# Gated cross-attention and a 4-bit FFN: x and ctx also loaded turned, centred and added on VectorE

## The chip, the cores and the metric

The kernel runs on the 8 cores of one Trainium2 chip, each with one of the 8 batch rows and all of the weights; the cores don't talk to each other. The metric is the device time in microseconds of the slowest core. Profiles show one execution; their rows are in microseconds from the start of a core's span.

## What is computed

```python
def _L0_xattn_ref(key, value, query):
    sim = jnp.einsum('ncs,nds->ncd', key, query) * KC ** (-0.5)     # KC = 128
    sim = jax.nn.softmax(sim, axis=1)
    return jnp.einsum('ncd,nds->ncs', sim, value)
...
def _L0_ffn_ref(x, gate.., up.., down..):
    Wg, Wu, Wd = (_dequant(...) for gate, up, down)   # (4-bit word - zero) * scale[group]; 512x1376, 512x1376, 1376x512
    h = jax.nn.silu(xf @ Wg) * (xf @ Wu)
    return h @ Wd
...
x = x + jnp.tanh(g_xattn[0]) * _L0_xattn_ref(ctx, ctx, _layernorm(x))
x = x + jnp.tanh(g_ffn[0]) * _L0_ffn_ref(_layernorm(x), ...)
```

Per core, x and ctx are 128 rows by 512 columns of fp32. `_layernorm` takes off the row's mean and divides by its deviation.

## The kernel before

The program is written engine by engine, with semaphores by hand; the order in the source of each engine is its order of execution. It has three stages.

**Attention.** `ctx_order` and `x_order` are the two inputs, rows on partitions. TensorE warms up on the tile `warm` (L746), turns both inputs by fp32 transposes (L806, L812), and spreads ctx's negative row sums over all partitions (L809). ScalarE copies the spread sums and x's transposes out of PSUM; VectorE writes `ctxT` centred (L509). The score is four fp32 matmuls, which the trace counts as eight (L820). VectorE takes the negative maximum of the score (L523) and scales it by `score_scale`, which GpSimd makes from the variance; ScalarE makes the exponential (L632); VectorE normalises `probs` (L532).

**x2T.** The FFN wants x2, which is x plus the attention, turned and with its mean off. Into the PSUM tiles `x2T_ps` TensorE first puts the turned `x_c` (x with its mean off, made by ScalarE at L626) by matmuls with the identity (L825), then adds ctx_c by probs (L840); `ctx_c` is made by GpSimd. ScalarE and VectorE copy a half of x2T each. Between L825 and L840 TensorE turns the one-hot picks (L831) and the tables of scales 1 and 0 (`turn_tables`, L798), which GpSimd has placed in `to_turn`. Behind L840 come the first gather of scales (`gather`, L695: scales of a tile's groups are picked by a one-hot matmul into a ring of four PSUM banks), and the matmul L844 with rows on partitions, which VectorE makes into the residual x2 (L544).

**FFN.** 24 projections (`project(j)`, `jobs`) go through three column chunks: chunk 0 has 352 columns, 1 and 2 have 512. A job takes one 128-row tile of gate or up. Its weight is `(byte - 8) * scale`, where the byte comes from `words[c]`, unpacked in place by VectorE, and the scale from the gather's bank: by VectorE for jobs 0 to 15 and for the first seven down tiles (`weight(n)`, L433), and by ScalarE and GpSimd together for the others ("late"). A gather waits for the weights that free its banks. `form_hidden(c)` on VectorE makes silu(gate) * up from ScalarE's `gate_tanh(c)` in two steps, gated (L444) and hidden (L454 to L462); TensorE turns it (L753) and multiplies by the down weights (L771). The semaphores `w_formed`, `gathered`, `x2T_copied`, `hidden_made` count these steps. `turn_hidden(0)` waits for the fourth down weight.

All loads are issued by SP in one queue, in the order of the source: ctx_order, x_order, tables, words[0], zeros, words[1], words[2], down_words.

Of the kernel before, what the change touches and what calls it, by code (L numbers as in the profile page):

```python
# [28 lines left out]
CORES = 8  # L29
P = 128  # L30
# [60 lines left out]
WARM_UP = 14  # L91
# [14 lines left out]
def build_program():  # L106
# [6 lines left out]
    ctx_order_in = dram("ctx_order_in", [P, D], F32)  # L113
    tables_in = dram("tables_in", [P, C_COLS + I_COLS + S_COLS], I32)
# [5 lines left out]
    with ExitStack() as stack:  # L120
# [7 lines left out]
        x_c = sb("x_c", [P, D], F32)  # L128
# [5 lines left out]
        neg_sums = sb("neg_sums", [P, P], F32)  # L134
# [18 lines left out]
        ctxT, xT, x2T = (sb(n, [P, KT, P], F32) for n in ("ctxT", "xT", "x2T"))  # L153
        probs = sb("probs", [P, P], F32)
        x2 = sb("x2", [P, D], F32)
        stats = sb("stats", [P, 3, 6], F32)
        moments = sb("moments", [P, 3, 2], F32)
# [7 lines left out]
        warm = sb("warm", [P, 2 * P], BF16)  # L165
# [6 lines left out]
        half_pow, veps1, _, score_scale, neg_max, exp_bias, exp_sum, exp_inv, veps2, rstd2, tanh_scale, h_scale, neg_mean, ctx_sum, tanh_x = (  # L172
# [5 lines left out]
        xT_ps, ctxT_ps, neg_sums_ps = [psum[:, bank, 0:2 * P] for bank in (0, 4)], psum[:, 1], psum[:, 3, 0:P]  # L178
# [40 lines left out]
        def table_place(c, gu):  # L219
# [4 lines left out]
        (first_table, x_order_loaded, ctx_order_loaded, tables_loaded, zeros_loaded, down_loaded, stored,  # L224
         warm_made) = (sem(n) for n in (
             "first_table", "x_order_loaded", "ctx_order_loaded", "tables_loaded", "zeros_loaded",
             "down_loaded", "stored", "warm_made"))
# [12 lines left out]
        (stats_made, moments_made, ctx_centred, pool_ln1, pool_ln2, x_centred, neg_mean_made) = (sem(n) for n in (  # L240
            "stats_made", "moments_made", "ctx_centred", "pool_ln1", "pool_ln2", "x_centred", "neg_mean_made"))
        (x_turned, ctx_turned, sums_spread, spread_copied, xT_copied, ctxT_copied, scored, max_made, bias_made, exp_made, tanh_x_made, inv_made, probs_made, valued,
         x2_made, x2T_made, x2T_copied, tanhs_made) = (sem(n) for n in (
             "x_turned", "ctx_turned", "sums_spread", "spread_copied", "xT_copied", "ctxT_copied", "scored", "max_made", "bias_made", "exp_made", "tanh_x_made", "inv_made",
# [9 lines left out]
        def _(sp):  # L254
# [13 lines left out]
        def _(pool):  # L268
# [10 lines left out]


            pool.wait_ge(stats_made, 1)
            pool.tensor_scalar(ctx_c[:, :], ctx_order[:, :], float(D), ctx_sum, ALU.mult, ALU.add).then_inc(ctx_centred, 1)


            pool.wait_ge(moments_made, 1)
# [692 lines left out]
```

## Time and profile before

| what | us |
|---|---|
| device time, median of 3 (54.03 to 55.46) | 54.05 |
| the profiled execution | 54.09 |
| its span on the slowest core (core 6) | 52.6 |
| spans of the 8 cores | 51.9 to 52.6 |
| TensorE busy on core 6 | 47.4 (90%) |
| VectorE busy | 33.7 (64%) |
| ScalarE busy | 23.8 (45%) |
| GpSimd busy | 26.4 (50%) |

The span goes from the first to the last instruction of a core; the profiled time is longer by what lies around it. Busy shares of different engines overlap.

### The profile page before, as it was taken

What the parts mean: (1) busy time and instruction counts of PE and PEld (TensorE: products, weight loads), DVE (VectorE), ACT (ScalarE), POOL (GpSimd) and SP (SyncE); (2) the same over time, 40 slices, a digit from 0 to 9 for tenths busy, and PEclk for the clock granted to TensorE, in tenths of its full rate; (3) what the DMA queues carried; (4) which work ended last, traced back from release to release, by engine and by line L of the source; (5) the groups of instructions that cost most, each with busy time, mean ns of one, the idle gap of its engine ahead of it and who ended that gap; (6) DMA issues with size and microseconds to landing.
All of it is one profiled execution on the core that took longest, in us unless ns stands there. A gap on an engine that the chain in (4) does not pass through costs nothing.

```text
span 52.6 us, 970 instructions; the slowest of 8 cores (51.9 to 52.6 us)
## 1 busy us (share of the span) xinstructions
PE 47.4 (90%) x229; PEld 27.4 (52%) x229; DVE 33.7 (64%) x70; ACT 23.8 (45%) x47; POOL 26.4 (50%) x54
## 2 busy tenths in 40 slices
PE   0799978999999999999999999999999999999800
PEld 0579956773555653323332524416478888885500
DVE  0108198578979959799679798997997300134430
ACT  0900266666006391298989999953162040000000
POOL 3796219177797000003799999999997000000000
PEclk9999999999999999999999999999999999999999
DMA  0399699989510000000000000000000000000022
GB/s 0 26 351 172 108 290 356 315 231 330 224 37 0 0 0 0 0 0 0 12 0 0 0 0 0 0 0 0 0 0 0 0 12 0 0 0 0 0 100 100
DMA packets 1445, 3.50 MB, mean 67 GB/s; under 512 B 160, under 2 KB 672, under 8 KB 1312
## 3 DMA queue, kind: packets, MB, share of 16 engines
q1 hardware_dynamic: 1296, 3.31, 22.8%
q10 hardware_dynamic: 144, 0.13, 0.7%
q8 instruction: 2, 0.03, 0.2%
q14 instruction: 3, 0.02, 0.1%
HBM read 3.18 MB, written 0.26 MB: 66 GB/s over the span
## 4 chain that ended last, share of the span: by engine, by line
PE 87%; DVE 3%; issue 2%; ACT 2%; DVEq 0%; ACTq 0%
PE psum L721 34%; PE psum L771 19%; PE psum L746 6%; PE psum L716 5%; PE psum L695 4%; PE psum L753 3%; PE psum L840 2%; PE psum L825 2%; PE psum L844 2%; PE psum L691 2%; PE psum L798 2%; PE psum L806 2%; ACT x_c L626 1%; PE psum L788 1%; DVE ctxT L509 1%
## 5 line engine op out<-in xcount | busy, mean ns | idle before, releaser
L721 PE MATMUL psum<-w_gu,x2T 128*128 128x512 f32 (+1 forms) x40 | 18.9, 588 | 0.0
L771 PE MATMUL psum<-w_down,hiddenT 128*128 128x256 f32 (+1 forms) x44 | 10.4, 385 | 0.0
L721 PEld LDWEIGHTS psum<-w_gu,x2T 128*128 128x128 f32 x40 | 6.7, 189 | 7.0 <-issue 6.2
L433 DVE SCALAR_TENSOR_TENSOR w_gu<-words,psum 128x352 f32<-128x352 uint8 (+1 forms) x16 | 8.8, 599 | 1.6 <-PE psum L695 1.4
L351 POOL TENSOR_TENSOR w_gu<-late_words,w_gu 128x512 f32<-128x512 bf16 x8 | 9.8, 1262 | 0.0
L771 PEld LDWEIGHTS psum<-w_down,hiddenT 128*128 128x128 f32 x44 | 8.0, 189 | 1.5 <-issue 0.2
L594 ACT ACTIVATE w_gu<-psum 128x512 f32<-128x512 f32 x8 | 4.3, 595 | 3.8 <-PE psum L695 3.8
L604 ACT ACTIVATE late_words<-words 128x512 bf16<-128x512 uint8 x8 | 4.6, 644 | 0.0
L746 PE MATMUL psum<-warm 128*128 128x256 bf16 x14 | 3.1, 418 | 1.6 <-DVE warm L500 1.6
L433 DVE SCALAR_TENSOR_TENSOR w_down<-down_words,psum 128x512 f32<-128x512 uint8 x7 | 4.4, 684 | 0.2 <-DVE down_words L411 0.2
L351 POOL TENSOR_TENSOR w_down<-late_words,w_down 128x512 f32<-128x512 bf16 x4 | 4.4, 1125 | 0.0
L339 POOL TENSOR_SCALAR small<-moments 128x1 f32<-128x1 f32 x1 | 0.2, 235 | 7.5 <-DVE moments L366 7.5
L617 ACT ACTIVATE hiddenT<-psum 128x512 f32<-128x512 f32 (+1 forms) x3 | 1.7, 562 | 4.6 <-PE psum L753 4.6
L474 DVE COPY down_sums<-psum 128x60 f32<-128x60 f32 x1 | 0.2, 220 | 4.7 <-PE psum L771 4.7
L746 PEld LDWEIGHTS psum<-warm 128*128 128x128 bf16 x14 | 2.0, 145 | 2.3 <-issue 1.6
L716 PE MATMUL psum<-w_gu,x2T 128*128 128x360 f32 x8 | 3.1, 473 | 0.0
L411 DVE TENSOR_SCALAR down_words<-down_words,tables 128x512 int32<-128x512 int32 (+1 forms) x3 | 3.1, 1045 | 0.0
L589 ACT ACTIVATE table<-psum 128x512 bf16<-128x512 bf16 x3 | 1.8, 594 | 2.8 <-PE psum L798 2.8
L462 DVE SCALAR_TENSOR_TENSOR hidden<-gated,small,psum 128x512 f32<-128x512 f32 x2 | 2.3, 1146 | 0.6 <-DVE gated L444 0.6
L612 ACT ACTIVATE tanh_g<-psum,small 128x512 f32<-128x512 f32 (+1 forms) x3 | 2.0, 661 | 1.3 <-PE psum L721 1.3
L695 PE MATMUL psum<-table,pick_gu 32*128 32x512 bf16 (+1 forms) x24 | 2.5, 361 | 0.0
L695 PEld LDWEIGHTS psum<-table,pick_gu 32*128 32x128 bf16 x24 | 0.6, 91 | 3.4 <-issue 3.3
(109 smaller groups left out, 66.3 us busy)
## 6 DMA issues: line engine op xcount, KB each, us to landing
words<-words_in SPq DMA_DIRECT2D x2, 512.0 KB, 9.0
down_words<-down_in SPq DMA_DIRECT2D x1, 1024.0 KB, 11.4
words<-words_in SPq DMA_DIRECT2D x1, 352.0 KB, 6.1
ctx_order<-ctx_order_in SPq DMA_DIRECT2D x1, 256.0 KB, 2.9
x_order<-x_order_in SPq DMA_DIRECT2D x1, 256.0 KB, 3.2
tables<-tables_in SPq DMA_DIRECT2D x1, 132.0 KB, 3.0
out<-y SPq DMA_DIRECT2D x1, 128.0 KB, 1.8
out<-y ACTq DMA_DIRECT2D x1, 128.0 KB, 1.8
```

The source lines that it names most:

```text
L351: pool.tensor_tensor(tile, late_words[:, n, :], tile, ALU.mult).then_inc(late_formed, 1)
L411: dve.tensor_scalar(tile, tile, ints[:, shift:shift + 1], ints[:, I_NIBBLES:I_NIBBLES + 1], ALU.logical_shift_right, ALU.bitwise_and).then ...
L433: dve.scalar_tensor_tensor(out=tile, in0=source.bitcast(U8).rearrange("p (n t) -> p n t", t=4)[:, :, byte], scalar=-CENTRE, in1=scale, op0 ...
L462: dve.scalar_tensor_tensor(out=hidden[:, FIRST_DOWN[c]:FIRST_DOWN[c] + KT, :].rearrange("p t (h r) -> p t h r", h=2), in0=gate.rearrange(o ...
L594: act.activation(to, gather_bank(gather_of(c, gu, t)), ACT.Copy).then_inc(scales_copied, 1)
L604: act.activation(late_words[:, late_of(c, gu, t), :], source.bitcast(U8).rearrange("p (n t) -> p n t", t=4)[:, :, byte], ACT.Copy, bias=-C ...
L612: act.activation(tanh_g[:, c % 2, 0:WIDTH[c]], psum[:, acc_bank(c, 0), 0:WIDTH[c]], ACT.Tanh, scale=tanh_scale).then_inc(tanh_made, 1)
L695: pe.matmul(gather_bank(n)[:, 0:WIDTH[c]], pick_gu[rows, t, :], table[rows, slot, 0:WIDTH[c]], start=True, stop=True, tile_position=(rows. ...
L716: mm = pe.matmul(psum[:, acc_bank(c, gu), 0:SHORT + 2 * GI], x2T[:, t, :], w_gu[c][:, gu, t, :], start=(t == 0), stop=(t == KT - 1), skip_ ...
L721: mm = pe.matmul(psum[:, acc_bank(c, gu), 0:WIDTH[c]], x2T[:, t, :], w_gu[c][:, gu, t, 0:WIDTH[c]], start=(t == 0), stop=(c > 0 and t == K ...
L746: pe.matmul(psum[:, 4, 0:2 * P], warm[:, 0:P], warm[:, :], start=True, stop=True)
L771: mm = pe.matmul(down_ps[half], hiddenT[:, i, :], w_down[:, i, columns], start=(i == 0), stop=(i == DT - 1), skip_group_check=True)
```

## The change

x and ctx come in a second time, turned by the host: `turned_in[half]` holds column tiles 2*half and 2*half+1 of both, 256 KB each. SP's queue becomes x_order, turned 0, turned 1, tables, ctx_order, zeros, words[0], and then as before. The transposes of x and ctx and their copies are gone. The means of x (from the statistics of x_order) are spread over the partitions by one matmul with the identity; VectorE takes them off the turned x (`xT_c`) and later adds `xT_c` to the values in PSUM to make x2T, both halves. ctx is used as it is in the score; its row sums are made by four one-column matmuls behind the score, copied with a minus sign by ScalarE, and used by GpSimd for `ctx_c`, later than before. GpSimd also takes the two `scale_part` splits from VectorE. The warm-up is 17 matmuls on a constant, and filler matmuls stand behind the spread and behind ctx's sum. The L844 matmul is cut into two halves, `turn_tables((0,))` stands behind the x2T matmuls, the second gather behind table 2, VectorE's residual ahead of weights 4 to 7, and `form_hidden(0)` ahead of the unpacking of the down words.

```diff
-WARM_UP = 14
+WARM_UP = 17
+FILL = (2, 4)
...
+    turned_in = [dram(f"turned{half}_in", [P, 2, 2, P], F32) for half in range(2)]
...
+        def ctxT(t):
+            return turned[:, t // 2, 1, t % 2, :]
...
         def _(sp):
+            sp.dma_start(x_order[:, :], x_order_in).then_inc(x_order_loaded, 16)
+            sp.dma_start(turned[:, 0, :, :, :], turned_in[0]).then_inc(turned0_loaded, 16)
+            sp.dma_start(turned[:, 1, :, :, :], turned_in[1]).then_inc(turned1_loaded, 16)
+            sp.dma_start(tables[:, 0:C_COLS + I_COLS + S_COLS], tables_in).then_inc(tables_loaded, 16)
             sp.dma_start(ctx_order[:, :], ctx_order_in).then_inc(ctx_order_loaded, 16)
-            sp.dma_start(x_order[:, :], x_order_in).then_inc(x_order_loaded, 16)
-            sp.dma_start(tables[:, 0:C_COLS + I_COLS + S_COLS], tables_in).then_inc(tables_loaded, 16)
+            sp.dma_start(z_words[:, :], zeros_in).then_inc(zeros_loaded, 16)
             sp.dma_start(words[0][:, :, :], words_in[0]).then_inc(words_loaded[0], 16)
-            sp.dma_start(z_words[:, :], zeros_in).then_inc(zeros_loaded, 16)
...
+            pool.wait_ge(tables_loaded, 16)
+            for n in range(1, PARTS):
+                if n > 1:
+                    pool.wait_ge(parts_made, n - 1)
+                pool.tensor_tensor(scale_parts[:, n, :], scale_parts[:, n - 1, :], high_half(scale_parts[:, n - 1, :]), ALU.subtract).then_inc(parts_made, 1)
+
+
+            pool.wait_ge(ctx_order_loaded, 16)
+            pool.wait_ge(ctx_sum_copied, 1)
+            pool.tensor_scalar(ctx_c[:, :], ctx_order[:, :], float(D), ctx_sum, ALU.mult, ALU.add).then_inc(ctx_centred, 1)
...
             dve.wait_ge(x_order_loaded, 16)
-            dve.bn_stats(stats[:, 1, :], x_order[:, :]).then_inc(stats_made, 1)
-            dve.wait_ge(ctx_turned, 1)
-            dve.wait_ge(spread_copied, 1)
+            ln_stats(0, x_order[:, :])
+            dve.wait_ge(means_spread, 1)
             for half in range(2):
...
+                dve.wait_ge((turned0_loaded, turned1_loaded)[half], 16)
+                dve.tensor_tensor(xT_c[:, 2 * half:2 * half + 2, :], turned[:, half, 0, :, :],
+                                  means_ps.unsqueeze(1).broadcast_to([P, 2, P]), ALU.subtract).then_inc(x_centred, 1)
+            for n in range(3):
+                group_step(n)
...
-            dve.wait_ge(x2T_made, 1)
-            dve.tensor_copy(x2T[:, 2:4, :], x2T_ps[1].rearrange("p (t m) -> p t m", t=2)).then_inc(x2T_copied, 1)
-            for n in range(4):
+            for half in range(2):
+                dve.wait_ge(x2T_made, half + 1)
+                dve.tensor_tensor(x2T[:, 2 * half:2 * half + 2, :], x2T_ps[half].rearrange("p (t m) -> p t m", t=2),
+                                  xT_c[:, 2 * half:2 * half + 2, :], ALU.add).then_inc(x2T_copied, 1)
+            for n in range(2):
                 weight(n)
             down_one_hots()
...
+            form_hidden(0)
             unpack(flat(down_words[:, 2:4, :]), down_loaded)
-            form_hidden(0)
...
-            act.wait_ge(sums_spread, 1)
-            act.activation(neg_sums[:, :], neg_sums_ps, ACT.Copy).then_inc(spread_copied, 1)
-            for half in range(2):
-                act.wait_ge(x_turned, half + 1)
-                act.activation(xT[:, 2 * half:2 * half + 2, :], xT_ps[half].rearrange("p (t m) -> p t m", t=2), ACT.Copy).then_inc(xT_copied, 1)
-            act.wait_ge(neg_mean_made, 1)
-            act.activation(x_c[:, :], x_order[:, :], ACT.Identity, bias=neg_mean).then_inc(x_centred, 1)
+            act.wait_ge(ctx_summed, 1)
+            act.activation(ctx_sum, ctx_sum_ps, ACT.Copy, scale=-1.0).then_inc(ctx_sum_copied, 1)
             act.wait_ge(tables_loaded, 16)
...
+            pe.wait_ge(moments_made, 1)
+            pe.matmul(means_ps, moments[:, 0, 0:1].broadcast_to([P, P]), ident[:, :], start=True, stop=True).then_inc(means_spread, 1)
+            keep_busy(FILL[0])
+
             for t in range(KT):
...
+                mm = pe.matmul(score_ps, xT_c[:, t, :], ctxT(t), start=(t == 0), stop=(t == KT - 1))
+            mm.then_inc(scored, 1)
             for t in range(KT):
...
+                mm = pe.matmul(ctx_sum_ps, ctxT(t), nc.const_aps.tensor(1.0, [P, 1], F32), start=(t == 0), stop=(t == KT - 1))
+            mm.then_inc(ctx_summed, 1)
+            keep_busy(FILL[1])
...
             turn_tables((1,))
-            pe.wait_ge(exp_made, 1)
-            turn_tables((0,))
             pe.wait_ge(ctx_centred, 1)
             pe.wait_ge(probs_made, 1)
...
+            turn_tables((0,))
             gather(0, RING)
...
+            residual(0)
             pe.wait_ge(x2T_copied, 2)
...
             for j in range(GU_JOBS):
                 project(j)
+                if j == 0:
+                    residual(1)
```

How the rows stand on the engines follows at three places. First ScalarE, from its start to the tables' copies; `small` holds the one-column values, among them ctx's sum. Before:

```order
2 L621 ACTIVATE neg_sums<-psum 128x128 [waits sums_spread]
3 L624 ACTIVATE xT<-psum 128x256 [waits x_turned] x2
4 L626 ACTIVATE x_c<-x_order,small 128x512 [waits neg_mean_made]
5 L628 ACTIVATE tanhs<-tables 128x2 [waits tables_loaded]
6 L630 ACTIVATE small<-tanhs 128x1 [waits tanhs_made]
7 L632 ACTIVATE probs,small<-psum,small 128x128 [waits bias_made]
8 L634 ACTIVATE pick_gu<-psum 128x512 [waits hot_turned]
9 L589 ACTIVATE table<-psum 128x512 [waits table1_turned]
10 L637 ACTIVATE x2T<-psum 128x256 [waits x2T_made]
```

Now:

```order
2 L615 ACTIVATE small<-psum 128x1 [waits ctx_summed]
3 L617 ACTIVATE tanhs<-tables 128x2 [waits tables_loaded]
4 L619 ACTIVATE small<-tanhs 128x1 [waits tanhs_made]
5 L621 ACTIVATE probs,small<-psum,small 128x128 [waits bias_made]
6 L623 ACTIVATE pick_gu<-psum 128x512 [waits hot_turned]
7 L583 ACTIVATE table<-psum 128x512 [waits table1_turned]
```

The four copies and x_c ahead of the tanhs are replaced by one copy of ctx's sum, and the copy of x2T is gone. Second TensorE, from the one-hot picks over x2T (psum<-probs,ctx_c) to the first two projections (psum<-w_gu,x2T). Before:

```order
14 L831 MATMUL psum<-ident_b,hot_gu 64x128 [waits ident_b_made,hot_made]
16 L798 MATMUL psum<-ident_b,to_turn 128x128 [waits scales_placed]
18 L798 MATMUL psum<-ident_b,to_turn 128x128 [waits exp_made,scales_placed]
20 L840 MATMUL psum<-probs,ctx_c 128x128 [waits ctx_centred,probs_made]
22 L695 MATMUL psum<-table,pick_gu 128x352 [waits pick_copied,table1_copied]
24 L844 MATMUL psum<-ctx_order,probs 128x512
25 L716 MATMUL psum<-w_gu,x2T 128x360 [waits x2T_copied,w_formed,hot_sum_made]
26 L721 MATMUL psum<-w_gu,x2T 128x352 [waits w_formed]
```

Now:

```order
8 L804 MATMUL psum<-const-float32-1.0,turned 128x1 x4
9 L733 MATMUL psum<-const-bfloat16-1.0 128x256 x4
10 L812 MATMUL psum<-ident_b,hot_gu 64x128 [waits ident_b_made,hot_made]
12 L785 MATMUL psum<-ident_b,to_turn 128x128 [waits scales_placed]
14 L819 MATMUL psum<-probs,ctx_c 128x128 [waits ctx_centred,probs_made]
16 L785 MATMUL psum<-ident_b,to_turn 128x128 [waits scales_placed]
18 L682 MATMUL psum<-table,pick_gu 128x352 [waits pick_copied,table1_copied]
20 L827 MATMUL psum<-ctx_order,probs 128x256
21 L703 MATMUL psum<-w_gu,x2T 128x360 [waits x2T_copied,w_formed,hot_sum_made]
22 L827 MATMUL psum<-ctx_order,probs 128x256
23 L708 MATMUL psum<-w_gu,x2T 128x352 [waits w_formed]
```

The second table's transposes moved behind x2T, and half of the 512-column matmul behind the first projection. Third VectorE, around the hidden of chunk 0. Before:

```order
39 L433 SCALAR_TENSOR_TENSOR w_gu<-words,psum 128x512 [waits gathered] x2
40 L411 TENSOR_SCALAR down_words<-down_words,tables 128x1024 [waits down_loaded]
41 L444 SCALAR_TENSOR_TENSOR gated<-tanh_g,psum 128x352 [waits tanh_made]
42 L454 SCALAR_TENSOR_TENSOR hidden<-gated,small,psum 128x256 [waits gated_made,projected,pool_ln2,hidden_cleared]
43 L457 SCALAR_TENSOR_TENSOR hidden<-gated,small,psum 128x96
44 L411 TENSOR_SCALAR down_words<-down_words,tables 128x512 [waits down_loaded] x2
45 L433 SCALAR_TENSOR_TENSOR w_down<-down_words,psum 128x512 [waits unpacked,gathered]
```

Now:

```order
35 L436 SCALAR_TENSOR_TENSOR w_gu<-words,psum 128x512 [waits gathered] x2
36 L447 SCALAR_TENSOR_TENSOR gated<-tanh_g,psum 128x352 [waits tanh_made]
37 L457 SCALAR_TENSOR_TENSOR hidden<-gated,small,psum 128x256 [waits gated_made,projected,pool_ln2,hidden_cleared]
38 L460 SCALAR_TENSOR_TENSOR hidden<-gated,small,psum 128x96
39 L414 TENSOR_SCALAR down_words<-down_words,tables 128x1024 [waits down_loaded]
40 L414 TENSOR_SCALAR down_words<-down_words,tables 128x512 [waits down_loaded] x2
41 L436 SCALAR_TENSOR_TENSOR w_down<-down_words,psum 128x512 [waits unpacked,gathered]
```

The first unpacking of the down words moved from ahead of gated to behind hidden.

## Rows read from the trace of the kernel before

**Rows 1.** The page: GB/s that core 6's DMA moved, 40 equal slices of 1.3 us.

```profile
GB/s 0 26 351 172 108 290 356 315 231 330 224 37 0 0 0 0 0 0 0 12 0 0 0 0 0 0 0 0 0 0 0 0 12 0 0 0 0 0 100 100
```

**Rows 2.** The cores: span and mean granted TensorE clock.

```profile
core 5: 52.5 us, clock 1.000
core 6: 52.6 us, clock 1.000
```

**Rows 3.** Chain of waits of core 6: start, us, what.

```profile
8.58 1.13 PE psum L825 x8
...
10.12 0.55 PE psum L798 x8
...
10.80 1.13 PE psum L840 x8
11.93 0.40 PE psum L695 x4
12.34 1.05 PE psum L844 x2
```

**Rows 4.** Timeline of core 6, TensorE: start, us, engine, line, operation.

```profile
5.40 0.64 PE L809 MATMUL psum<-ident,small 128*128 128x128 f32 x2
...
5.82 1.01 PE L812 MATMUL psum<-ident,x_order 128*128 128x128 f32 x4
...
7.16 0.97 PEld L820 LDWEIGHTS psum<-ctxT,xT 128*128 128x128 f32 x8 [0.68 <-issue]
...
7.19 1.13 PE L820 MATMUL psum<-ctxT,xT 128*128 128x128 f32 x8 [0.35 <-DVE ctxT L509]
```

**Rows 5.** Timeline of core 6, VectorE.

```profile
4.03 0.69 DVE L503 TENSOR_REDUCE small<-ctx_order 128x1 f32<-128x512 f32 x1 [2.57 <-DMA ctx_order<-ctx_order_in]
...
6.51 0.76 DVE L509 SCALAR_TENSOR_TENSOR ctxT<-psum,neg_sums 128x256 f32<-128x256 f32 x2 [1.05 <-ACT neg_sums L621]
...
23.13 0.69 DVE L364 BATCH_NORM_STATS2 stats<-x 128x6 f32<-128x512 f32 x1
23.92 0.18 DVE L366 BATCH_NORM_AGGREGATE moments<-stats 128x2 f32<-128x6 f32 x1
```

**Rows 6.** Timeline of core 6, ScalarE.

```profile
8.34 0.19 ACT L628 ACTIVATE tanhs<-tables 128x2 f32<-128x2 f32 x1
8.62 0.20 ACT L630 ACTIVATE small<-tanhs 128x1 f32<-128x1 f32 x1
9.32 0.46 ACT L632 ACTIVATE probs<-psum,small 128x128 f32<-128x128 f32 x1 [0.50 <-DVE small L526]
```

**Rows 7.** Timeline of core 6, GpSimd.

```profile
4.91 0.69 POOL L282 TENSOR_SCALAR ctx_c<-ctx_order,small 128x512 f32<-128x512 f32 x1 [0.49 <-DVE small L503]
...
8.57 0.36 POOL L296 COPY to_turn<-tables 128x36 bf16<-128x36 bf16 x2
```

**Rows 8.** Timeline of core 5: VectorE's first operation, TensorE's score and x2T.

```profile
4.96 0.69 DVE L503 TENSOR_REDUCE small<-ctx_order 128x1 f32<-128x512 f32 x1 [3.50 <-DMA ctx_order<-ctx_order_in]
...
7.31 1.13 PE L820 MATMUL psum<-ctxT,xT 128*128 128x128 f32 x8 [0.62 <-ACT xT L624]
...
10.79 0.46 PE L840 MATMUL psum<-probs,ctx_c 128*128 128x128 f32 x2
```

**Rows 9.** Timeline of core 6 around the hidden of chunk 0, by engine.

```profile
27.68 0.56 ACT L612 ACTIVATE tanh_g<-psum,small 128x352 f32<-128x352 f32 x1
...
27.85 0.96 DVE L411 TENSOR_SCALAR down_words<-down_words,tables 128x1024 int32<-128x1024 int32 x1
28.74 0.51 DVE L444 SCALAR_TENSOR_TENSOR gated<-tanh_g,psum 128x352 f32<-128x352 f32 x1
...
32.73 2.48 DVE L433 SCALAR_TENSOR_TENSOR w_down<-down_words,psum 128x512 f32<-128x512 uint8 x4 [0.18 <-DVE down_words L411]
...
34.92 0.39 PE L691 MATMUL psum<-table,pick_down 32*128 32x512 bf16 x3
```

**Rows 10.** Landing of the two loads issued at L261, core 6.

```profile
DMA to landing us min/median/max: 8.7/9.0/9.4
```

More of the change, by code:

```diff
@@ L546, in _ @@
                                      op0=ALU.mult, op1=ALU.add).then_inc(x2_made, 1)
+            for n in range(4, 8):
+                weight(n)
             unpack(flat(words[1]), words_loaded[1])
@@ L555, in _ @@
             dve.wait_ge(x2_made, 1)
-            ln_stats(2, x2[:, :])
+            ln_stats(1, x2[:, :])
             sum_split(1)
@@ L839, in _, with residual @@
             for t in range(KT):
-                mm = pe.matmul(x2T_ps[t // 2][:, t % 2 * P:(t % 2 + 1) * P], ctx_c[:, t * P:(t + 1) * P], probs[:, :], start=False, stop=True,
-                               skip_group_check=True)
-            mm.then_inc(x2T_made, 1)
+                mm = pe.matmul(x2T_ps[t // 2][:, t % 2 * P:(t % 2 + 1) * P], ctx_c[:, t * P:(t + 1) * P], probs[:, :], start=True, stop=True)
+                if t % 2 == 1:
+                    mm.then_inc(x2T_made, 1)
+            turn_tables((0,))
             gather(0, RING)
-            pe.matmul(x2_ps, probs[:, :], ctx_order[:, :], start=True, stop=True).then_inc(valued, 1)
+            def residual(half):
+                pe.matmul(x2_ps[:, half * HALF:(half + 1) * HALF], probs[:, :], ctx_order[:, half * HALF:(half + 1) * HALF],
+                          start=True, stop=True).then_inc(valued, 1)
+            residual(0)
             pe.wait_ge(x2T_copied, 2)
@@ L859, in _ @@
                     turn_tables((2,))
+                if j in GATHERS_BEHIND:
+                    first = RING * (GATHERS_BEHIND.index(j) + 1)
+                    gather(first, min(first + RING, len(picked)))
                 if j == 4:
@@ L973, with turned @@
     order = rows_of(np.arange(D)).T.reshape(-1)
-    ins = [{"x_order_in": np.ascontiguousarray(x[b][:, order]),
-            "ctx_order_in": np.ascontiguousarray(ctx[b][:, order]), **shared} for b in range(CORES)]
+    def turned(rows):
+        return np.ascontiguousarray(rows[:, order].T.reshape(KT, P, P).transpose(1, 0, 2))
+    ins = [{"x_order_in": np.ascontiguousarray(x[b][:, order]), "ctx_order_in": np.ascontiguousarray(ctx[b][:, order]),
+            **{f"turned{half}_in": np.stack([turned(a[b])[:, 2 * half:2 * half + 2] for a in (x, ctx)], axis=1) for half in range(2)},
+            **shared} for b in range(CORES)]
     r = run_bass_kernel_spmd(build_program(), ins, core_ids=list(range(CORES)))
```

94 lines of the change are left out of this document (24 added, 70 removed).

## The prediction

> **What bounds the kernel now.** I began with the cores, since the time is that of the slowest: core 6 spans 52.6 us and core 5 has 52.5 [rows 2]. The execution took 54.09 us, so 1.49 us lie around the span; the median is 54.05, and sums against 54.09 hold for it too. The chain of waits of core 6 [rows 3] says what binds: it stays on TensorE almost throughout. I call T0 the start of the matmuls x2T (ctx_c by probs, L840). On core 6 T0 is 10.80 and the span ends 41.8 us later; on core 5 it is 10.79 and 41.7 us are left [rows 2, 3, 8]. Behind T0 TensorE runs without a gap, so two things move the end: T0, and work or stalls put on TensorE behind it. The change cuts into the way to T0.
>
> On core 6 that way is: ctx_order has landed and VectorE starts at 4.03 [rows 5]; transposes, copies and the score matmuls end at 7.19 + 1.13 = 8.32 [rows 4]; the exponential starts 1.00 later at 9.32 [rows 6]; T0 follows 1.48 later. Call the end of the score S. On core 5 the first load is late (VectorE starts at 4.96), S is 7.31 + 1.13 = 8.44 and T0 2.35 later [rows 8].
>
> **The way to the score.** Removed are eight fp32 transposes, three copies by ScalarE, two centring steps by VectorE, the spread of ctx's sum and the eight x_c matmuls of 1.13 us [rows 3]. In their place, from the landing of x_order (now first in SP's queue, where ctx_order was, so I give it its landing): statistics and their aggregation, 23.13 to 23.92 + 0.18, so 0.97 [rows 5]; a handover, about 0.1; the spread of the means, an fp32 128x128 pair, 0.64 on core 6 at L809 [rows 4]; handover; two subtractions of 128x256 from PSUM and SBUF, priced as the pair at L509, 0.76 [rows 5]; handover; then the second half of the score, since the first runs beside the second subtraction: half of 1.13, 0.57 [rows 4]. That is 0.97 + 0.64 + 0.76 + 0.57 + three handovers of 0.1 = 3.24. The new S on core 6 is 4.03 + 3.24 = 7.3, 1.0 earlier. On core 5, whose TensorE was already at the fast pace there, the spread costs about 0.15 to 0.2 less: 4.96 + 3.1 = 8.05, only 0.4 earlier. The gain on core 6 is larger because its transposes ran at the slow level of the clock: four at L812 take 1.01 us, while eight matmuls of the same size at L820 take 1.13 [rows 4].
>
> The warm-up (17 instead of 14, on a constant, with no memset ahead) and the filler of 2 and 4 end before what they precede is ready; I cost them at nothing, and what hides them is the wait for the statistics and for the one-hots. If the clock comes no sooner, this cover is gone; that is a rival below.
>
> **From the score to T0.** Here the change adds a wait. ctx's sum is now made on TensorE, behind the score, by four fp32 matmuls with the turned ctx as weights and one column; ScalarE's first job is to copy it, and tanhs, tanh_x and the exponential are queued behind this wait. The trace has no one-column fp32 matmul. Below, it costs its columns alone, almost nothing; above, its weight loads, and eight of that size at L820 keep the loader 0.97 us [rows 4]. I take 0.9, since the weights are what is large here, and it overlaps the score's tail by about 0.05. The copy starts about 0.92 behind S; tanhs follow 0.11 later, as one small instruction behind another; from tanhs to tanh_x is 8.62 - 8.34 = 0.28 [rows 6]; the exponential can start 0.11 after that: S + 1.42. Before it started at S + 1.00 on core 6 and at S + 2.35 - 1.48 = S + 0.87 on core 5. So the added wait gives back 0.42 or 0.55. Core 6: exponential at 8.72, T0 at 10.20, 0.60 earlier. Core 5: 9.47 and 10.95, 0.16 later than now.
>
> The Trainium skill would have it otherwise. "TensorE: Matmul & The Clock Gate", Back-to-back issue gap, lists moving sizes from 1 to 64 columns at about 60 cycles per matmul, which for eight is near 0.2 us; its LDWEIGHTS section says that a weight load goes by its columns, whatever the rows. By the first the sum below would be some 0.55 us lower.
>
> **What else could hold T0.** GpSimd now makes ctx_c (0.69) after that copy, behind two scale splits moved over from VectorE, and the two short table copies (0.36) come behind ctx_c [rows 7]. ctx_c would run from S + 1.2 to 1.9, the copies to 2.3, table 1 is turned by TensorE in 0.28 (half of 0.55, [rows 3]) to S + 2.65. T0 is S + 2.90, so the cover is 0.25 and I cost it at nothing. VectorE loses two splits and gains nothing ahead of the max; its index steps wait for tables, now fourth in the queue behind 768 KB instead of 512.
>
> **Behind T0.** Three edits. (1) turn_tables((0,)) moves from ahead of T0, where it was covered by the softmax, to behind the x2T matmuls: + 0.28, on TensorE's path. (2) The residual matmul, 1.05 [rows 3], is cut into halves, one of them behind the first projection; the total is the same. The second copy of x2T goes to VectorE with an added read of xT_c: both are done 1.7 after T0, and the first weight 2.15 after it; TensorE comes to the first projection at T0 + 1.13 + 0.28 + 0.40 + 0.53 = T0 + 2.3 [rows 3]. Covered, barely; VectorE has the residual's add between its weights instead of an idle stretch, and reaches weight 8 within 0.1 of where it did. (3) form_hidden(0) goes ahead of the unpacking of the down words. Before, VectorE used the time until the tanh of ScalarE (27.68 + 0.56 = 28.24) for the unpacking (27.85, 0.96 us) and started gated at 28.74 [rows 9]. Now it stands at this wait, starts at about 28.31, 0.43 earlier, and has the unpacking's 0.9 still to do: the down weights, whose four take from 32.73 to 35.21, come 0.46 later. TensorE's gather at 34.92 needs the third and the turning of hidden behind it the fourth; their slack was 0.2 to 0.3, so TensorE stalls 0.27. What is queued behind that wait is all of VectorE; who waits is TensorE.
>
> **Sum.** Core 6: -0.60 + 0.28 + 0.27 = -0.05. Core 5: +0.16 + 0.28 + 0.27 = +0.71, so 53.2 us of span: a core whose first load is late is the slowest after the change, while before its lateness was hidden by others' slow transposes. 53.2 + 1.49 gives **54.7 us**, 1.2% above.
>
> **The queue of loads.** Both halves of turned add 512 KB ahead of words[0], whose place by bytes becomes that of words[1] now. The rate in the busy slices is 290 to 356 GB/s, with 231 in one [rows 1]; at 300 that is 1.7 us. On core 6 the quicker of the two L261 loads took 8.7 us to land [rows 10]; issued at 3.37, words[1] was there at 12.07. VectorE needs words[0] at T0 + 0.1, some 10.3 to 11.0. In the forecast it comes by then. The Trainium skill ("DMA: Bandwidth & Descriptors", Where 436 GB/s comes from) puts a core's share of its memory at about 358 GB/s; by that it would be 1.4 us, and the sum is unchanged. The trace's best slice, 356, agrees with it.
>
> **Rivals.**
> A. The one-column matmuls are cheap, so the exponential waits for VectorE's max as now. For: nothing but one column moves. Against: every fp32 weight load at L820 is as long as its matmul. T0 is 0.55 earlier than forecast: 54.15.
> B. The whole gain stands: A holds, no core has a late first load, and neither the table nor form_hidden costs. On core 6 T0 is then 7.15 + 2.48 = 9.63 and the end 1.17 earlier: 52.9, just over 2% faster. Against it is that (1) is plain work on a full TensorE.
> C. Slower, by words[0] landing late. If it lands at 12.07 as in [rows 10], unpacking and the first weight at some 0.62 each (2.48 for four, [rows 9]) and the two x2T steps at 0.76 put the first projection at 14.07 where the chain now has it at 12.34 + 1.05 = 13.39 behind the whole residual; half of the residual, 0.53, comes on top: + 1.21, with (3) + 1.48: 55.6. From a landing at about 11.6 on the slowest core it decides the sign by more than 2%. For: 512 KB more stand ahead of it in one queue, whose L261 loads landed 8.7 and 9.4 us after issue. Against: the other cores need not be as late as core 6.
> D. TensorE is still at the slow level in the score and ctx's sum, since it idles between the spread and the first half. At the pace of L812 eight score matmuls cost 0.9 more and the sum's loads 0.3: on core 6 -0.05 + 1.2 = 1.15 more, 55.2. On core 6 the fast pace came only between L812 and L820.
>
> **How the numbers follow.** Forecast 0.42, A 0.20, B 0.08, C 0.20, D 0.10. A measurement of this kernel tells about 2% from no change, so 53.0 and 55.1 are the bounds. Faster: B, 0.08. Slower: C and a part of D, 0.23. Same: 0.69. The range leaves out B and the far end of C: 53.5 to 55.8. The forecast's own is 54.3 to 55.1.
>
> **What would show it.** Each step has its place: the score ends 0.4 to 1.0 earlier; ScalarE's first wait is for ctx's sum and the exponential starts about 1.4 behind the score; TensorE idles ahead of T0 instead of running x_c; table 0 stands between x2T and the gather; VectorE waits for tanh ahead of gated, and TensorE has a gap at the gather of the last down weights; span less T0 is 42.3. Wrong would be a T0 held by the index steps (tables late) or by turned's second half, a gap ahead of the first projection (words[0]), or TensorE waiting for VectorE in the first eight projections.

## The result and the profile after

The changed kernel takes 59.17 us (median of 4 runs, 58.87 to 60.79) against 54.14 us (54.03 to 55.46) for the kernel before on the same chip: a ratio of 1.092, 95% interval [1.082, 1.102], so slower by 9%. The forecast was 54.7 with a range to 55.8.

The profiled execution took 60.79 us. Its slowest core, 6, spans 59.3 us; core 1 spans 54.1, and the other six lie between 56.5 and 57.6. It is 1.6 us above the median; the other executions have slowest spans of 57.3 to 57.7 and, like it, some cores at a granted clock of 0.93 to 0.97, which the kernel before does not show, so the lowered clock belongs to the effect. Two questions are in these spans: why seven cores are 2.4 us and more behind core 1, and why even core 1 is 1.5 us slower than the slowest core before [rows 2].

First the chain of waits of core 6, the kernel after (start, us, what; it answers to [rows 3]):

```profile
1.06 3.63 DMA x_order<-x_order_in
4.79 0.70 DVE stats L376
...
5.91 0.78 PE psum L791 x2
...
7.42 2.04 PE psum L801 x8
9.47 1.51 PE psum L804 x8
...
12.05 0.37 POOL to_turn L308 x2
...
13.15 1.99 PE psum L819 x8
...
17.41 1.20 PE psum L703 x2
...
33.51 0.57 ACT tanh_g L606
...
35.99 3.47 DVE down_words L414 x3
```

L791 is the spread of the means, L801 the score, L804 ctx's sum, L819 the x2T matmuls, whose start I called T0. The chain no longer stays on TensorE: it goes over the statistics and the spread at the start and over VectorE at 34 us. And the matmuls are slow. The eight score matmuls take 2.04 us where eight of the same shape took 1.13 [rows 4]; so do the x2T matmuls, and the first projection's pair takes 1.20. The last idle time in front of them is seen in TensorE's timeline. Core 6 and then core 1, both of the kernel after (start, us, line, operation, [idle before, what ended it]):

```profile
5.91 0.77 PE L791 MATMUL psum<-ident,moments 128*128 128x128 f32 x2 [1.03 <-DVE moments L378]
...
7.42 2.04 PE L801 MATMUL psum<-turned,xT_c 128*128 128x128 f32 x8 [0.32 <-DVE xT_c L508]
9.26 1.71 PE L804 MATMUL psum<-const-float32-1.0,turned 128*128 128x1 f32 x8
...
13.09 2.04 PE L819 MATMUL psum<-probs,ctx_c 128*128 128x128 f32 x8
```

```profile
5.28 0.63 PE L791 MATMUL psum<-ident,moments 128*128 128x128 f32 x2 [0.40 <-DVE moments L378]
...
6.65 1.30 PE L801 MATMUL psum<-turned,xT_c 128*128 128x128 f32 x8 [0.52 <-DVE xT_c L508]
7.79 0.95 PE L804 MATMUL psum<-const-float32-1.0,turned 128*128 128x1 f32 x8
...
10.80 1.13 PE L819 MATMUL psum<-probs,ctx_c 128*128 128x128 f32 x8
```

The same instructions at two paces: 2.04 against 1.30 for the score, 1.71 against 0.95 for ctx's sum, 2.04 against 1.13 for the x2T matmuls; T0 is 13.09 and 10.80. Core 1 alone kept the fast pace from the score to the x2T matmuls. On core 2, whose record shows the clock change, four windows of the kernel after and one of the kernel before (window and its length; busy us and count of TensorE's matmuls, its weight loads, VectorE, ScalarE and GpSimd; granted clock PEclk, DMA share, GB/s):

```profile
6.50:7.50 1.00, 0.68 (x4) 0.52 (x4) 0.28 (x1) 0.00 (x0) 0.00 (x0) 1.00 1.00 250
7.78:9.50 1.72, 1.72 (x9) 1.72 (x9) 0.84 (x4) 0.00 (x0) 0.85 (x2) 0.50 0.94 304
12.60:14.60 2.00, 2.00 (x11) 1.94 (x11) 1.11 (x3) 0.61 (x2) 1.77 (x5) 0.50 1.03 334
14.70:17.00 2.30, 2.20 (x14) 1.18 (x12) 2.15 (x5) 0.60 (x1) 1.82 (x7) 1.00 0.30 125
```

```profile
7.78:9.50 1.72, 1.56 (x14) 1.40 (x13) 1.46 (x7) 1.13 (x4) 1.23 (x4) 1.00 0.98 302
```

So the core had the 2.4 GHz level, lost it between the halves of the score, and worked at 1.2 GHz through ctx's sum and the x2T matmuls; in the kernel before it has the full clock at the same time. What TensorE did ahead of the fall, core 2, after:

```profile
5.37 0.46 PE L791 MATMUL psum<-ident,moments 128*128 128x128 f32 x2 [0.67 <-DVE moments L378]
...
6.57 0.68 PE L801 MATMUL psum<-turned,xT_c 128*128 128x128 f32 x4 [0.52 <-DVE xT_c L508]
7.78 1.19 PE L801 MATMUL psum<-turned,xT_c 128*128 128x128 f32 x4 [0.53 <-DVE xT_c L508]
```

Three gaps of 0.67, 0.52 and 0.53. Core 6's windows show PEclk 1.00 throughout, although its matmuls run at half pace until about 20 us; there the durations are to be believed, not the record.

**The 6.7 us of core 6** (59.3 less 52.6 [rows 2]), against the forecast's terms for that core. T0 was forecast at 10.20 and came at 13.09. Three pieces give 2.92: the first load, now x_order, landed 0.76 later than ctx_order did in [rows 5] (VectorE starts at 4.79); from there the score ends 4.67 later, at 9.46, where 3.24 was forecast, + 1.43; from the score to T0 are 3.63 instead of 2.90, + 0.73. Behind T0, the stretch to the transpose of the sums (L717 after, L730 before) takes 12.82 us against 9.37; of these 3.45, core 1 at the fast pace shows 0.54, the rest is pace. TensorE then stalls 0.95 for the first down weight. -0.60 (the forecast's gain) + 2.92 + 0.54 + 2.9 + 0.95 = 6.7.

**The stall.** VectorE, core 6, after (it answers to [rows 9]), then TensorE there:

```profile
34.17 0.52 DVE L447 SCALAR_TENSOR_TENSOR gated<-tanh_g,psum 128x352 f32<-128x352 f32 x1 [0.41 <-ACT tanh_g L606]
...
35.91 3.54 DVE L414 TENSOR_SCALAR down_words<-down_words,tables 128x1024 int32<-128x1024 int32 x3
```

```profile
41.66 0.39 PE L678 MATMUL psum<-table,pick_down 32*128 32x512 bf16 x3 [0.95 <-DVE w_down L436]
```

VectorE stands 0.41 at tanh, as forecast, and all three unpackings now lie behind it, in front of the first down weight.

### The profile page after: what moved, and what is told of

The parts are those of the page before. It is cut to its first block, busy times and chain, and to the rows that moved or that the text cites. A ratio compares the mean times of both kernels' runs of the same rounds, so it can differ in the third digit from the quotient of the medians.

```text
span 59.3 us, 964 instructions; the slowest of 8 cores (54.1 to 59.3 us)
## 1 busy us (share of the span) xinstructions
PE 53.0 (89%) x232; PEld 31.3 (53%) x232; DVE 33.9 (57%) x66; ACT 22.0 (37%) x43; POOL 27.2 (46%) x56
## 4 chain that ended last, share of the span: by engine, by line
PE 66%; DVE 13%; issue 7%; DMA 6%; ACT 2%; POOL 1%; DVEq 1%; ACTq 0%; POOLq 0%
PE psum L708 18%; PE psum L758 17%; DMA x_order<-x_order_in 6%; DVE down_words L414 6%; PE psum L703 5%; PE psum L682 4%; PE psum L801 3%; PE psum L827 3%; PE psum L819 3%; PE psum L804 3%; PE psum L740 2%; DVE w_down L436 2%; PE psum L785 2%; PE psum L791 1%; DVE stats L376 1%
## 5 line engine op out<-in xcount | busy, mean ns | idle before, releaser
L733 PE MATMUL psum<-const-bfloat16-1.0 128*128 128x256 bf16 x23 | 5.4, 417 | 1.1 <-PEq L108 1.1
L733 PEld LDWEIGHTS psum<-const-bfloat16-1.0 128*128 128x128 bf16 x23 | 3.3, 152 | 2.2 <-issue 1.1
L703 PE MATMUL psum<-w_gu,x2T 128*128 128x360 f32 x8 | 3.8, 564 | 0.0
L376 DVE BATCH_NORM_STATS2 stats<-x_order 128x6 f32<-128x512 f32 x1 | 0.7, 694 | 4.8 <-DMA x_order<-x_order_in 4.8
```

The costliest lines, as they stand in the source:

```text
L703: mm = pe.matmul(psum[:, acc_bank(c, gu), 0:SHORT + 2 * GI], x2T[:, t, :], w_gu[c][:, gu, t, :], start=(t == 0), stop=(t == KT - 1), skip_ ...
L733: pe.matmul(psum[:, 4, 0:2 * P], nc.const_aps.tensor(1.0, [P, P], BF16), nc.const_aps.tensor(1.0, [P, 2 * P], BF16), start=True, stop=True)
```

## The experiments

Each has its median and range, and its ratio to the kernel before, run on the same chip. Where a kernel follows from another, its median is read against that of the other; the kernels ran on three chips, on which the kernel before took 54.31, 54.08 and 54.2 us, so differences of 0.2 us between them say nothing.

**Is it the clock? Both gaps filled.** After, with

```diff
-WARM_UP = 17
-FILL = (2, 4)
+WARM_UP = 22
+FILL = (8, 8)
```

> The changed kernel with 22 warm-up matmuls instead of 17 and fillers of 8 and 8 instead of 2 and 4. Theory of the clock: TensorE stands idle 1.0 us ahead of the spread of the means and again ahead of the score, so most cores run at the slow level (0.50 granted where recorded) from the score to 14 or 20 us. With the idle filled, the score's eight matmuls take 1.13 instead of 2.04 us and x2T 1.13 instead of 2.04, on most cores, and the time falls by 2.5 to 4 us to 55 to 56.5. Rival (the loads): the score waits for the late half of turned, so fillers change nothing or add what they cost, up to 1 us: 59 to 60.

Measured: 56.54 us (56.44 to 56.76), ratio 1.043 [1.037, 1.050]; 2.6 us less than after, by work that computes nothing, at the low end of the 2.5 to 4 expected. TensorE of core 2:

```profile
7.41 1.05 PE L801 MATMUL psum<-turned,xT_c 128*128 128x128 f32 x8
8.30 0.95 PE L804 MATMUL psum<-const-float32-1.0,turned 128*128 128x1 f32 x8
...
11.38 1.13 PE L819 MATMUL psum<-probs,ctx_c 128*128 128x128 f32 x8
```

Every core has T0 between 10.78 and 11.74 (12.55 to 13.16 on seven in after) and spans of 53.9 to 54.9. This shows that the clock is the largest part of the loss, 2.6 us of 5.0.

**Which gap?** The fillers alone (WARM_UP stays 17, FILL (8, 8)), and the warm-up alone (WARM_UP 22, FILL stays (2, 4)):

> The changed kernel with its warm-up of 17 and the fillers of 8 and 8 (the idle time ahead of the spread of the means stays, the later ones are filled). If the idle ahead of the score is what loses the clock: 56.5 to 57, as with both filled. If the idle ahead of the spread is: 58 to 59.2, most cores still slow in x2T.

> The kernel after, with WARM_UP 22 in place of 17 and the fillers between the halves left as they are (2, 4). With after (59.2), fillers alone (57.6) and both (56.5) it fills a square. Theory 1, the gap ahead of the spread of the means is where TensorE loses its fast level: the five more warm-up transposes alone keep it, most cores start the x2T matmuls at 11 to 12 us, and the time is 56.5 to 57.0. Theory 2, either gap alone is enough to lose it: 57.5 to 58.5, with the score matmuls at 1.5 to 2.0 us on some cores. Theory 3, the level is lost between the halves whatever stands ahead: 58.8 to 59.5.

Measured: fillers alone 57.64 us (56.5 to 57.8; in three of four executions one core is some 1 us behind the rest, in the fourth none), warm-up alone 57.9 us (57.74 to 59.26), ratio 1.067 [1.061, 1.074]. With after at 59.2 and both at 56.5 that is a square: 1.5 for the one, 1.3 for the other, 2.6 together. On the medians neither gap alone is the cause. How much the gap ahead of the spread costs rests on whether one core falls behind: the execution with fillers alone in which none did took 56.5, as with both. With the warm-up only, the level lasts through the score, which the expectation had slow, and is lost ahead of the x2T matmuls on half the cores. TensorE of core 4, warm-up only:

```profile
8.71 0.68 PE L801 MATMUL psum<-turned,xT_c 128*128 128x128 f32 x4 [1.53 <-DVE xT_c L508]
...
11.77 0.59 PE L785 MATMUL psum<-ident_b,to_turn 128*128 128x128 bf16 x4 [0.72 <-POOL to_turn L308]
12.29 2.05 PE L819 MATMUL psum<-probs,ctx_c 128*128 128x128 f32 x8
```

With the fillers only it is late to come: core 4's gap of 0.83 ahead of the spread is followed by a score of 1.92, then a ctx sum of 1.23 and x2T matmuls of 1.13.

**Does the kernel before hang on its warm-up too?** Before, with WARM_UP 6 in place of 14:

> The kernel before with a warm-up of 6 matmuls instead of 14, so that TensorE idles about 1 us or more ahead of the first transposes; no load and no order is changed. Theory of the clock: the fast pace comes later or is lost, x2T runs at the slow pace on several cores, and the time grows by 2 to 4 us to 56 to 58. Rival (the clock follows the loads or other work, not the gap): within 0.7 us of 54.1.

Measured: 54.83 us (54.61 to 55.03), ratio 1.010 [1.002, 1.019]. My 56 to 58 was missed. TensorE of core 2:

```profile
4.41 1.09 PE L806 MATMUL psum<-ident,ctx_order 128*128 128x128 f32 x4 [1.36 <-DMA ctx_order<-ctx_order_in]
...
7.12 2.05 PE L820 MATMUL psum<-ctxT,xT 128*128 128x128 f32 x8 [0.30 <-DVE ctxT L509]
8.96 1.91 PE L825 MATMUL psum<-ident,x_c 128*128 128x128 f32 x8
```

After a gap of 1.36 it is at half pace longer (x_c matmuls 1.91 for 1.13), yet the fast level comes with the work and then stays: the one-hots, the tables and the x2T matmuls follow without a gap. I read from this that the work which the change removes was also what kept TensorE occupied; no run takes that work off and leaves the loads as they were, so this is argued and not shown. The kernel before loses 0.5 us to a poor warm-up; the kernel after loses 1.1 to 1.5 to either of its gaps, by the medians above.

**form_hidden(0) put back** behind the first unpacking, in after, where it stood before:

```diff
-            form_hidden(0)
             unpack(flat(down_words[:, 2:4, :]), down_loaded)
+            form_hidden(0)
```

> The changed kernel with form_hidden(0) put back behind the unpacking of the first down words. Theory of the stall: in the changed kernel TensorE stands 0.95 us at the gather of the last down weights, because VectorE first waits for the tanh and then unpacks; undone, that gap is gone or under 0.2 us and the time is 0.7 to 0.95 us lower than the changed kernel's 59.2, about 58.3. Rival (the clock explains everything, the stall is its echo): the gap stays, time unchanged.

Measured: 58.43 us (57.82 to 59.56), ratio 1.078 [1.068, 1.088]; 0.74 less than after; the intervals of the two ratios overlap, and the next pair shows the same difference with less scatter. The wait of TensorE at L678 is gone from its list of waits, so the stall came from this one moved line. Why it was 0.95 and not 0.27, VectorE's unpackings by their forms show (busy, mean ns; after, then this kernel, core 6):

```profile
L414 DVE TENSOR_SCALAR down_words<-down_words,tables 128x512 int32<-128x512 int32 x2 | 2.7, 1380 | 0.0
```

```profile
L414 DVE TENSOR_SCALAR down_words<-down_words,tables 128x512 int32<-128x512 int32 x2 | 2.1, 1088 | 0.0
```

The two small unpackings are 0.3 us longer each where form_hidden(0) stands ahead of all three: 0.6 that I hadn't counted, on top of the 0.3. What makes them longer wasn't taken apart.

**Both repairs together**, the fuller fillers and form_hidden(0) back:

> Both edits of the first two: fillers (22, 8 and 8) and form_hidden(0) back behind the unpacking. If clock and stall are separate causes their gains add: 56.5 less 0.75 to 0.95 gives 55.6 to 55.8, and the kernel is then 1.3 to 1.5 us behind the one before, all of it from late loads, the queue behind ctx's sum and table 0. Rival (the stall only mattered with a slow clock): 56.3 or more.

Measured: 55.87 us (55.66 to 56.72), ratio 1.031 [1.027, 1.035]: 0.67 below the kernel with both gaps filled and form_hidden(0) moved. The two losses add. The level is not safe yet. In the profiled execution, the slowest of the four with 56.72, core 6 stands between the halves of the score, because turned's second half is late, and has lost the level at the x2T matmuls:

```profile
8.46 0.68 PE L801 MATMUL psum<-turned,xT_c 128*128 128x128 f32 x4 [1.40 <-DVE xT_c L508]
...
12.06 2.05 PE L819 MATMUL psum<-probs,ctx_c 128*128 128x128 f32 x8
```

Core 4 stands 1.52 at the same place and keeps it (x2T in 1.13). So late loads can reach the time by way of the clock as well.

**The table behind x2T.** The same kernel with table 0 alone ahead of the x2T matmuls again:

```diff
             turn_tables((1,))
+            pe.wait_ge(exp_made, 1)
+            turn_tables((0,))
...
-            turn_tables((0,))
             gather(0, RING)
```

> The kernel with the fuller clock cover and form_hidden(0) put back (it measured 55.9 us), with table 0 alone turned ahead of the x2T matmuls, as the kernel before has it. The prediction charged this move 0.28 us. Theory 1, it costs that: 55.5 to 55.7. Theory 2, TensorE waits there for GpSimd's copy of the table's words in both orders and the move costs nothing, or table 0 ahead even delays the x2T matmuls: 55.8 to 56.1.

Measured: 55.89 us (55.47 to 56.39), ratio 1.028 [1.022, 1.035]: no difference, the second theory. GpSimd holds the tables. TensorE and GpSimd of core 4:

```profile
11.75 0.67 PE L785 MATMUL psum<-ident_b,to_turn 128*128 128x128 bf16 x8 [0.58 <-POOL to_turn L308]
```

```profile
10.60 0.69 POOL L301 TENSOR_SCALAR ctx_c<-ctx_order,small 128x512 f32<-128x512 f32 x1 [0.73 <-DMA ctx_order<-ctx_order_in]
11.24 0.36 POOL L308 COPY to_turn<-tables 128x36 bf16<-128x36 bf16 x2
```

The copies come behind ctx_c, ctx_c behind ctx's sum, and TensorE waits 0.58 for them ahead of the tables. The tables turned ahead of T0 then push T0 back. Behind T0 the move saves 0.14 of the span less T0 (42.04 for 42.18, the mean of the cores at the fast pace), not 0.28.

**The queues shortened too.** That kernel with table 0 ahead, and besides ctx_c behind the two short table copies on GpSimd and the copy of ctx's sum behind tanhs and tanh_x on ScalarE (the waits move with them):

```diff
-            pool.tensor_scalar(ctx_c[:, :], ctx_order[:, :], float(D), ctx_sum, ALU.mult, ALU.add).then_inc(ctx_centred, 1)
...
                              high_half3(scale_parts[:, :, 0:LONG_COLS]).rearrange("p c (u g) -> p u c g", g=GI)).then_inc(scales_placed, 1)
...
+            pool.tensor_scalar(ctx_c[:, :], ctx_order[:, :], float(D), ctx_sum, ALU.mult, ALU.add).then_inc(ctx_centred, 1)
...
-            act.wait_ge(ctx_summed, 1)
-            act.activation(ctx_sum, ctx_sum_ps, ACT.Copy, scale=-1.0).then_inc(ctx_sum_copied, 1)
             act.wait_ge(tables_loaded, 16)
...
             act.activation(tanh_x, tanhs[:, 0:1], ACT.Copy, scale=1.0 / D).then_inc(tanh_x_made, 1)
+            act.wait_ge(ctx_summed, 1)
+            act.activation(ctx_sum, ctx_sum_ps, ACT.Copy, scale=-1.0).then_inc(ctx_sum_copied, 1)
```

> e5 with three orders changed: ScalarE makes tanhs and tanh_x ahead of the copy of ctx's sum, GpSimd makes ctx_c behind the table copies instead of ahead, and table 0 is turned ahead of x2T again. Theory of the queues: the exponential starts 0.3 to 0.4 us earlier, and table 0's 0.25 us leaves TensorE's path: 0.5 to 0.7 us less than e5, 55.0 to 55.3. Rival (late loads hold T0: the index steps, and behind them max and the exponential, wait for tables at about 8.2): only table 0 counts, 0.2 to 0.3 less.

Measured: 55.28 us (54.85 to 55.39), ratio 1.020 [1.015, 1.024]: 0.6 less. It is the best version with the turned loads, and still slower than before. What is left starts with a transfer. The chain of its slowest core, 4, and TensorE there:

```profile
1.96 6.10 DMA turned<-turned_in
8.15 0.43 DVE xT_c L508
...
8.72 0.68 PE psum L801 x4
```

```profile
6.78 0.68 PE L801 MATMUL psum<-turned,xT_c 128*128 128x128 f32 x4
8.72 0.68 PE L801 MATMUL psum<-turned,xT_c 128*128 128x128 f32 x4 [1.26 <-DVE xT_c L508]
```

The second half of turned lands at 8.06, and the score stands 1.26 us for it. T0 is 11.86 here and 10.63 on the quickest core; before, T0 is 10.1 to 10.8. Not all that is left lies ahead of T0: span less T0 is 42.0 to 42.1 and was 41.7 to 41.8. On core 4 TensorE comes to the first projection 2.34 behind T0 and waits a little there, and the second projection starts 3.45 behind T0, where before it was 3.03 (core 6):

```profile
14.20 0.84 PE L703 MATMUL psum<-w_gu,x2T 128*128 128x360 f32 x2 [0.18 <-issue]
```

**Can the queue be mended?** First, in the kernel with both repairs, the tables' load and the second half of turned change places:

> e5 with tables and the second half of turned swapped in SP's queue. Theory of place in the queue: what stands third is served while packets take long (4.4 to 6.5 us); tables (132 KB) lands at 5.5 to 7 instead of 8.2, the half of turned at 7.5 to 8.3 instead of 7.1 to 7.9. The score then ends 0.3 to 0.5 later, but VectorE's index steps no longer stand ahead of the max: within 0.3 us of e5. Rival (it is turned's own layout that is slow): turned's half still takes 5.1 to 5.9 from its issue and tables is as late as before.

Measured: 56.52 us (55.82 to 56.84), ratio 1.036 [1.030, 1.042], against 1.031 [1.027, 1.035] without the swap: no gain, and the intervals overlap, so that it is slower isn't settled. On core 2 the second half lands at 8.18, and VectorE makes the index steps behind it in its order, so early tables help nobody:

```profile
8.28 0.42 DVE L508 TENSOR_TENSOR xT_c<-turned,psum 128x256 f32<-128x256 f32 x1 [2.22 <-DMA turned<-turned_in]
8.62 0.17 DVE L385 SCALAR_TENSOR_TENSOR index<-tables 128x20 f32<-128x20 int32 x1
```

Second, in the version with the shorter queues, both turned loads are issued from ScalarE's queue:

> The kernel with the fuller clock cover, form_hidden(0) put back and the three shorter waits (it measured 55.3 us), with the two turned loads issued from ScalarE's queue at the program's start, no longer from SyncE's third and fourth place. Theory 1, the place in SyncE's queue sets the landing of the second half: each load issued on SyncE starts some 0.1 us or more behind the last, so two issues fewer bring x, the tables and the second half earlier, xT_c's second half ends 0.3 to 0.8 us earlier, and the time falls to 54.5 to 55.0. Theory 2, the 16 DMA engines are the limit between 4 and 7 us, whichever queue feeds them: the second half lands where it did, 55.1 to 55.5. A third way: the turned loads now take bandwidth from x, the moments end later, the spread means with them, and it goes to 55.8 or more.

Measured: 57.5 us (57.28 to 60.38), ratio 1.061 [1.053, 1.068], 2.2 us more; the third way of the expectation, and more of it than I had put. I take it that x_order no longer has the DMA engines to itself at the start; what the trace shows is that it lands later. The chain of core 7, the slowest:

```profile
1.07 5.13 DMA x_order<-x_order_in
...
9.29 1.71 PE psum L801 x8
```

x_order takes 5.13 us there and 3.3 to 4.9 on the others, where it took 2.7 to 3.5 in the version with the shorter queues; the spread comes later, and where x_order is late the score runs at the slow pace again (1.71 here). Spans are 52.7 to 55.7.

**The loads alone.** The kernel before, with the two turned loads ahead of the tables and nothing that uses them:

```diff
             sp.dma_start(x_order[:, :], x_order_in).then_inc(x_order_loaded, 16)
+            for half in range(2):
+                sp.dma_start(turned[:, half, :, :, :], turned_in[half]).then_inc(turned_loaded, 16)
             sp.dma_start(tables[:, 0:C_COLS + I_COLS + S_COLS], tables_in).then_inc(tables_loaded, 16)
```

> The kernel before with the two turned loads added to SP's queue behind x_order and ahead of tables; nothing waits for them but the end. Theory of the loads: 512 KB in front delay tables and words[0] by 1.7 to 2.5 us each, tables land at 7 to 8 us (behind what VectorE's index steps need at 7.5) and words[0] at 10 to 11, so T0 (start of the x2T matmuls) moves by 0.3 to 1.0 us and the time by as much, 54.4 to 55.2. If loads also cost the clock, more than 56. Rival: hidden, 54.1.

Measured: 55.5 us profiled, and 57.08, 58.73 and 59.01 in other executions. In the profiled one every core has the fast pace in the x2T matmuls, and T0 is at 11.62 to 12.25, on the slowest core 1.4 later than before and more than the 0.3 to 1.0 expected. Its chain, on core 5, goes over the tables:

```profile
2.90 6.26 DMA tables<-tables_in
9.36 0.13 DVE tables L411
```

In that place the 512 KB alone cost 1.4 us of T0. The other three executions have two to four cores each at a mean granted clock of 0.94 to 0.97, scattered over the chip; in seven executions of the kernel before on that chip no core is below 0.987. The expectation had said that more than 56 would mean that loads cost the clock. That they can, without any work taken off TensorE, is what these times suggest; there is no trace of one of them, so what TensorE waited for there stays open.

## Why the prediction was wrong

**What bounds: right.** T0 and what stands on TensorE behind it do set the end. In the kernels whose clock holds, the span less T0 is 41.9 to 42.3 with form_hidden(0) back (43.2 on one core of the version with ScalarE's queue, where words[0] is late) and 43.1 to 43.4 without; forecast was 42.0 for all but form_hidden. But of the 0.45 between 42.18 and the 41.73 of before table 0 is only 0.14; the other 0.3 is work and a wait at the first two projections, a stretch that I had called "covered, barely".

**The failed step: the fillers "at nothing".** I wrote that what hides them is the wait for the statistics, asked only whether the fillers themselves cost time, and never priced what they are there for. Rival D had the mechanism (idle time between the spread and the first half) but 0.10 of the chance, and a price of 1.2 that ended at T0; on core 6 the slow pace holds 0.91 of the 1.43 (the score in 2.04 for 1.13), the 0.73 and the 2.9 behind T0, some 4.5. The rows were in my hands: [rows 4] shows a TensorE with one gap, 0.35, from the transposes to the score, and I took that work out without asking what the clock would do between the fewer, shorter pieces. On the median the experiments put this part at 2.6 us of 5.0. Whether the level was lost because work was taken away, or because the later loads opened gaps, they don't separate: the wait for turned's second half is one of the gaps on five of the eight cores (0.20 to 1.25 us), and the kernel with the loads alone was above 57 us in three of its four executions.

**The way to the score.** On core 6 the statistics took 0.99 as forecast (0.97), the spread 0.77 (0.64). On core 1, at the fast pace, the score ended 3.80 after VectorE's start (4.15 to 6.65 + 1.30), where 3.24 was forecast. Of the 0.56, 0.20 is a wait for turned's second half; the rest is small excess at the spread, the subtractions and the last matmuls. On five other cores of this kernel that half landed at 7.1 to 7.9. VectorE, core 1, after:

```profile
4.15 0.69 DVE L376 BATCH_NORM_STATS2 stats<-x_order 128x6 f32<-128x512 f32 x1 [4.15 <-DMA x_order<-x_order_in]
...
6.70 0.42 DVE L508 TENSOR_TENSOR xT_c<-turned,psum 128x256 f32<-128x256 f32 x1 [0.20 <-DMA turned<-turned_in]
```

**The ctx sum: right in size.** Eight one-column matmuls took 0.95 us in the timeline at the fast pace (0.80 to the next line's start) and 1.71 at the slow one; I took 0.9. So one column does not make these matmuls cheap, and rival A falls. The Trainium skill ("TensorE: Matmul & The Clock Gate", Back-to-back issue gap) gives the 60 cycles for 1 to 64 columns as the gap of an isolated matmul and says that in a stream of weight loads and matmuls the spacing is set by both. The trace agrees with the second: 0.12 us each here, where 60 cycles would be an estimate of 0.2 us for all eight. The prediction had used the first for its lower figure.

The stretch behind the score came as forecast where the clock held: on core 1 the score ends at 7.95, the exponential starts at 9.33, 1.38 later (forecast 1.42), and T0 is 2.85 behind the score (2.90). What was off is the cover of 0.25 over GpSimd's chain (score, sum, copy, ctx_c, copies, table 1): there was none, and TensorE waited 0.15 to 0.72 for the copies of the tables' words. Taking both queues apart gave back 0.6, about the 0.42 to 0.55 that the forecast had charged for the wait.

**Table 0 behind x2T, + 0.28: not so.** Moved back alone it gave nothing: ahead of T0 GpSimd held it as well, and behind T0 it had cost 0.14.

**form_hidden(0), + 0.27: too small.** 0.7 on the median, 1.0 in span less T0, a stall of 0.95 on core 6. The wait at tanh and the unpacking behind it were as worked out; the unpackings' own lengthening, 0.6, was not in it.

**The queue of loads.** words[0] (rival C) landed some 6.9 us after its issue and stands in no chain shown; in the version with ScalarE's queue it took 9.3 us and heads the chain of core 3. I followed the last of the delayed loads and not the first. Those that decided are turned's second half and, right behind the new bytes, the tables; the prediction had named both among its signs of being wrong, and priced neither. In the profile of the best version the slowest span is 1.3 longer than before. Its T0 is 1.05 later than the slowest before, with turned's second half at the head of its chain, and some 0.3 lies behind T0, as said above. That late landings are all of the 1.05 is an inference from the chain, not shown by a run in which the half lands early.

The medians, one repair after the other: clock 2.6, form_hidden 0.7, GpSimd's and ScalarE's queues 0.6, and a remainder of 1.2 against before. That they make up the 5.0 is no proof, since each is the difference from the last and the remainder is what is left. Of these the forecast had the queues in full, 0.3 of form_hidden, and nothing of the clock.

## What to carry to other kernels

Work that is taken off TensorE in a start-up phase may be what keeps its clock up: list the gaps that will stand between what is left, waits for loads among them, and price everything behind them at both paces, not up to the next milestone only. Filler matmuls that end early are not free because they fit into a wait: longer ones took this kernel from 9% behind to 4%, although gaps of up to 0.93 us were left. And 512 KB put ahead in a start-up queue was paid here first by the next load in line; a second queue made them compete with the first load instead, and cost 2.2 us.

## What the runs showed of the hardware

On core 2 of the kernel after the fast level fell after gaps of 0.67, 0.52 and 0.53 us, with about 0.7 us of work between one and the next; core 1, with 0.40 and 0.52, and 0.33 and 0.46 behind ctx's sum, kept it. The length of one gap does not decide: with the longer fillers core 2 kept the level over 1.96 us between the halves of the score (tables third), and core 6 lost it after 1.40 (both repairs). In the kernel before with the short warm-up the level came in spite of a gap of 1.36, behind it, and stayed.

The recorded granted clock can read 1.00 over matmuls at half pace (core 6, after: 2.04 us for eight fp32 128x128 matmuls that take 1.05 to 1.13 at the fast pace). It may be that the state ahead of the first change is not in the record; no run settles that.

A 128x512 int32 unpacking by VectorE took 1380 ns in one place and 1088 in another, with no wait shown; on the other cores the two are within 5 ns of these.
